# Two bodies of one condition: where TensorE's jump over the body it does not run stands

**Profile.** One profiled execution on the slowest core, in us unless ns is written; L12 is line 12 of the kernel. 1 busy time (PEld: TensorE's weight loads), 2 busy tenths in 40 slices (PEclk: granted clock), 3 DMA queues, 4 the chain that ended last, 5 costly groups with the idle time before them and its releaser, 6 DMA issues.

```text
span 262.3 us, 5045 instructions
## 1 busy us (share of the span) xinstructions
PE 231.7 (88%) x1814; PEld 179.4 (68%) x1814; DVE 205.2 (78%) x422; ACT 144.0 (55%) x288; POOL 107.8 (41%) x183
## 2 busy tenths in 40 slices
PE   6599977988997898789599999999989599899992
PEld 2479555655665566457469999999977467677782
DVE  5578998888987988975652968787999887998742
ACT  2410561379678778767659839515634617373620
POOL 8366254252436006527236091176047471840000
PEclk9887997999999999999979999999999979999999
DMA  6860000006200000012001000000000000001012
GB/s 213 339 224 2 1 1 0 2 0 216 112 0 9 0 2 5 2 18 109 2 5 37 8 0 0 2 0 2 0 0 2 2 1 2 0 0 42 0 43 77
DMA packets 3641, 9.75 MB, mean 37 GB/s; under 512 B 536, under 2 KB 920, under 8 KB 3360
## 3 DMA queue, kind: packets, MB, share of 16 engines
q1 hardware_dynamic: 3616, 9.41, 10.0%
HBM read 8.23 MB, written 1.05 MB: 35 GB/s over the span
## 4 chain that ended last, share of the span: by engine, by line
PE 69%; DVE 12%; ACT 6%; issue 5%; DMA 4%; POOL 2%; SPq 1%; DVEq 0%; POOLq 0%; ACTq 0%
PE ring L771 11%; PE ring L773 10%; PE ring L772 10%; PE ring L777 8%; PE pv L878 6%; PE ring L832 5%; PE ring L1048 4%; DVE nm L1154 4%; PE pv L1063 3%; PE psx L908 3%; PE psx L858 3%; DMA stage_b<-in_wqkv 2%; PE psx L1038 2%; ACT qstk L650 2%; DMA qstk<-stage_a 2%
## 5 line engine op out<-in xcount | busy, mean ns | idle before, releaser
L1154 DVE TENSOR_REDUCE nm<-ring 128x2 f32<-128x512 f32 x64 | 41.2, 687 | 3.2 <-PE ring L832 1.9
L589 ACT ACTIVATE ps<-psx 128x1024 f32<-128x1024 f32 x32 | 31.0, 1024 | 8.7 <-PE psx L858 8.6
L771 PE MATMUL ring<-wqkv_hi,xm_hi 128*128 128x512 f32 (+1 forms) x64 | 24.1, 377 | 0.7 <-DVE stage_b L1403 0.5
L832 PE MATMUL ring<-kstk,qstk 64*128 64x256 f32 x128 | 16.0, 324 | 9.5 <-DVE nm L1154 7.7
L579 ACT ACTIVATE xmt<-ring,mod 128x256 f32<-128x256 f32 x16 | 8.2, 562 | 26.1 <-PE ring L777 26.1
L773 PE MATMUL ring<-wqkv_hi,xm_lo 128*128 128x512 f32 (+1 forms) x64 | 22.4, 350 | 0.0
L772 PE MATMUL ring<-wqkv_lo,xm_hi 128*128 128x512 f32 (+1 forms) x64 | 22.4, 350 | 0.0
L832 PEld LDWEIGHTS ring<-kstk,qstk 64*128 64x128 f32 x128 | 10.4, 188 | 17.4 <-DVE nm L1154 11.9
L435 POOL TENSOR_TENSOR rstd<-ve,half_neg 128x2 f32<-128x2 f32 x12 | 9.1, 758 | 29.9 <-DVE ve L1123 26.7
L771 PE MATMUL ring<-xm_hi,w_sb 128*128 128x256 f32 x64 | 18.6, 291 | 0.4 <-ACT ps L688 0.4
L479 POOL TENSOR_TENSOR qn<-qk 128x512 f32<-128x512 f32 x8 | 8.2, 1046 | 25.2 <-DVE qk L1259 12.8
(11 more groups left out here) (196 smaller groups left out, 682.6 us busy)
## 6 DMA issues: line engine op xcount, KB each, us to landing
stage_a<-in_wada SPq DMA_DIRECT2D x3, 512.0 KB, 8.5
xs<-in_x SPq DMA_DIRECT2D x4, 256.0 KB, 7.5
stage_a<-in_wfc SPq DMA_DIRECT2D x1, 1024.0 KB, 4.7
stage_b<-in_wfc SPq DMA_DIRECT2D x1, 1024.0 KB, 7.4
out<-x SPq DMA_DIRECT2D x4, 256.0 KB, 2.0
stage_b<-in_wqkv SPq DMA_DIRECT2D x1, 768.0 KB, 6.2
stage_a<-in_wqkv SPq DMA_DIRECT2D x1, 768.0 KB, 4.3
row<-in_rows SPq DMA_DIRECT2D x1, 394.0 KB, 7.8
```

What stands on the lines that cost most here:

```text
L589: a.activation(ps[:, n % 4], psx[:, n % 2], ACT.Exp).then_inc(exp_done, 1)
L771: mm(dst, lhs[0], rhs[0], start=start, stop=False)
L832: last = mm(dst[par][:, qc * L:(qc + 1) * L], qstk[rows_, b % 2, p, qc * P:(qc + 1) * P], kstk[rows_, b % 2, p, :], start=True, stop=not w ...
L1154: v.tensor_reduce(nm[:, :, par, p], bank(key).rearrange("p (q n) -> p q n", q=TB), AX.X, ALU.max, negate=True).then_inc(ring_dve, 1)
```

**Starting point.**

| what | value |
|---|---|
| median of 3 runs | 264.31 us |
| the profiled execution's own time | 264.05 us |
| its span, first to last instruction | 262.3 us |
| TensorE (PE) busy | 231.7 us, 88% of the span, 1814 matmuls |
| VectorE (DVE) busy | 205.2 us, 78% |
| ScalarE (ACT) busy | 144.0 us, 55% |
| GpSimd (POOL) busy | 107.8 us, 41% |
| chain that ended last, by engine | PE 69%, DVE 12%, ACT 6%, issue 5%, DMA 4%, POOL 2% |
| mean granted TensorE clock | 0.967 of full speed |

**Computes.**

```
# block 0: 16 heads of 16, conditioned norm, an additive bias (1,1,256,256) on the scores
scores = einsum('bhqd,bhkd->bhqk', qn, kn) + attn_bias
x = x + (softmax(scores) @ v) @ Wproj.T ... * gamma1
h = gelu_tanh((ln(x) * (scale2 + 1) + shift2) @ Wfc1.T + bfc1)
x = x + (h @ Wfc2.T + bfc2) * gamma2
# block 1: 4 heads of 64, cosine similarity, rotary embedding, a boolean mask
x = softmax(where(mask, q @ k.T, -1e30)) @ v @ Wout.T + x
```

**Modification.** The rest of the list moves from behind the two bodies into both of them. `AFTER_SCORES` goes. TensorE executes the same steps in the same order; no other engine's code is touched.

```diff
 FIRST_SCORE = min(i for i, step in enumerate(ORDER) if step[0] == "max0")
-AFTER_SCORES = max(i for i, step in enumerate(ORDER) if step[0] == "score0") + 1
...
             bias_flag = nc.tensor.value_load(flag[0:1, 0:1], min_val=0, max_val=1 << 20)
             with nc.tensor.If(bias_flag == 0):
-                walk(ORDER[FIRST_SCORE:AFTER_SCORES], False)
+                walk(ORDER[FIRST_SCORE:], False)
             with nc.tensor.If(bias_flag != 0):
-                walk(ORDER[FIRST_SCORE:AFTER_SCORES], True)
-            walk(ORDER[AFTER_SCORES:], False)
+                walk(ORDER[FIRST_SCORE:], True)
```

**Predicted.** TensorE, busy 88% of the span, was taken to bound the kernel, with a taken branch pausing it mid-program. 264.05 - 3.9 (middle) + 0 (last jump) = 260.15, against the median 260.4, stated as 260.2 us; range 258.6 to 262.2.

**Outcome.** Run time went down by 1.3%.

The changed kernel took 261.16 us (median of 22 runs, 257.12 to 263.01) against 265.67 us (22 runs, 261.11 to 267.73) for the kernel before. Executions of one kernel differ by some 6 us, so the ratio is taken from the fast ones alone: 0.9867, 95% interval 0.983 to 0.9903, that is 3.5 us less (2.6 to 4.5), while the medians of all runs differ by 4.5. The gain is under 2%, and its interval is clear of no change. The profiled execution took 261.05 us with a span of 259.3 us at a mean clock of 0.967, the same clock as the one before, whose span was 262.3 us.

A forecast was written before the change was run, and what follows sets the result against it.

The forecast's parts named there:

- The jump leaves the middle: In front of normed1:0, one taken branch with 2.74 us of visible TensorE idle goes; gain with later steps 3.9 us.
- VectorE's cast: Split of xmt ahead of the first fc1: its wait takes back 0.2 us, gain 3.8; if the cast is quicker, 4.0.
- From about 134 on all engines are 3.9 us earlier in the same pattern: After the first fc1, nothing TensorE waits for is tied to absolute time, so 3.9 us should reach the end.
- The jump comes last: Behind the last matmul, the added 3.53 us branch hides behind the last addition and output transfer; cost 0.
- the 1.0 us of margin: At the end, slack left between the 3.53 us branch's end at 261.0 and the barrier's wait for SyncE until 262.0.
- Rival 1: After the middle pause, half clock stays or a wait replaces it; only 2.74 us idle goes, 261.3 us; chance 0.11.
- Rival 2: Half-clock stretch from 209.5 to 212.9 goes too, 1.5 us more gained, 258.6 us; chance 0.12.
- Rivals 3 and 4: Jump at the end shows in part, price growing with distance, 262.1 us (0.08); or in full and more (0.04).
- Rival 5: Code is laid out so that a jump stays in the middle; 264.1 us, chance 0.05.

The follow-up runs named there:

- skip60: Kernel before, jump in its old place in the middle, but over 60 filler matmuls instead of the bias steps; branch 0.37 us, median 262.51 us in 4 runs.
- skip600: Kernel before, jump in its old place, but over 600 filler matmuls instead of the bias steps; profiled once, branch 3.36 us, shift -0.60 us.
- two_end_jumps: Changed kernel plus a third false condition over 600 filler matmuls at the end; profiled once, last matmul to span end 7.95 us instead of 3.44.
- after_again: The changed kernel itself timed once more on the same chip; ratio to before 0.9885 (0.9835 to 0.9935, 12 runs).
- swap: Changed kernel with GpSimd's xbias0:3 moved behind split_w2 instead of ahead of split1:0; profiled once, shift -3.38 us, last jump 4.77 us.
- no_condition: Changed kernel with both conditions left out, TensorE walking all steps once without the bias; ratio to before 0.9943 (0.9903 to 0.9983), median 263.47 us.
- apart4: Changed kernel with GpSimd's xbias0:3 waiting for VectorE's normed1:1 rows and subtraction L511 cut into four; ratio to before 0.9882 (0.9825 to 0.9939).
- jump_dense: Changed kernel, but the full jump in the middle, right in front of fc2:1 where TensorE has no other wait; profiled once, shift from -3.42 to +3.71 us.
- apart: Changed kernel with GpSimd's xbias0:3 waiting until VectorE has written the normed1:1 rows; ratio to before 0.9852 (0.9795 to 0.9909, 6 runs).
- jump_at_wait: Changed kernel, but the full jump in the middle, in front of turn1:1.1 where TensorE waits 2.3 us on VectorE; ratio to before 0.994 (0.9902 to 0.9978).

**Why the prediction was right, and where it was not.**

The time, 261.16 against 260.2 forecast, lies in the range, and the gain of 3.5 us (2.6 to 4.5) is near the 3.9. The mechanism held, but some of the agreement is luck. The forecast started from a median of 264.31 us in 3 runs; over 22 runs it is 265.67, and 3.9 less than that is 261.8. In any two executions the low clock late in the program can add or take 1.4 us, and the two profiled ones differ by 3.0. By its steps:

- *The jump leaves the middle, 2.74 us of pause*: right, and shown by skip60 and skip600, which differ only in how much code is skipped. Full clock from 128 to 140, the wait of `value0:3.3` for L588, and the first `fc1` 3.98 us earlier came as worked out (4.1 and 3.8 to 4.0). VectorE's cast took 0.43 us, so the first `fc1` was not held by the split.
- *"From about 134 on all engines are 3.9 us earlier in the same pattern"*: this step failed. GpSimd's `xbias0:3` did not move, since it hangs on VectorE's addition of `proj0:2`, for which TensorE's part is done ahead of the old jump, while VectorE's `norm1:1` moved 2.4 us towards it (134.43 before; 132.23 less the 0.22 by which the last scores are later, 132.01). They met: 2.20 instead of 0.73 us, 3.99 down to 2.86 and back up to 3.42. I had looked at when GpSimd's work ends (133.51), for the start of L511, but not at who runs beside it. Apart from the clock, the middle gives 3.42, not 3.9.
- *The jump comes last, at 0*: right for this kernel (3.61 us, slack 4.5). That slack is what hides it is shown by two_end_jumps. But its price at the end was found between 3.41 (after_again) and 4.98 us, so the 1.0 us of margin that I gave is at times used up, as in swap.
- *Rival 1, the low clock stays*: refuted, for it went in every profile without the pause and came back in skip600 with it. The shift grows from 2.81 us at the first transpose to 3.99 at the first `fc1`; I put these 1.2 us down to full clock, less the wait for the exponential.
- *Rival 2, the other low clock goes*: not by the change. It is in the changed kernel's two profiles at about 207 and missing in those of no_condition, two_end_jumps and apart4, and in jump_dense's behind the same pause. It is worth 1.4 us. The changed kernel's own executions had mean clocks of up to 0.993, so I take it for chance by execution and not for a matter of the kernel.
- *Rivals 3 and 4*: distance does not set the price. *Rival 5*: refuted.

Much of the spread of the timings goes with this clock. The execution's time, averaged over those of two sets of runs each with the same mean granted clock: before 262.9 us at 0.972 to 0.974 (11 runs), 264.6 at 0.965 to 0.968 (6), 265.4 at 0.959 to 0.961 (12); changed 260.4 (9), 261.4 (15), 262.7 (4). At equal clock the change gives 2.5 to 3.2 us. The changed kernel's executions also had the higher clock more often, as one would expect with one low stretch less; this can make up the rest of the measured 3.5.

**What to carry to other kernels.**

In this kernel a forward jump of TensorE's sequencer past code that it has not at hand took some 3.5 us, whether 600 or 2030 matmuls were skipped, and one badly placed cost 7.1 us in all. Put the false condition's jump behind the last work, where the output's transfer covers it, or make what is skipped short. Look at a branch by its own line: the views of busy work call it "issue". When a stall of several us goes, the engines that hung on it move and those that did not stay; ask which pairs of operations now run at once, on VectorE and GpSimd above all.

**What the runs showed of the hardware that was not expected.**

- GpSimd and VectorE held each other up in some operations on SBUF. Beside GpSimd's L494 and L495 VectorE's pair at L1135 took 2.20 us, and 0.73 alone; beside L511 (4.6 us) `at_lo` took 2.14, and 0.69 alone. GpSimd paid too: L494 took 1.25 us beside VectorE's L1145, and 0.72 alone. Not every pair collides: VectorE's reciprocals and products that read PSUM kept 0.25 to 0.26 and 0.49 us beside L494 and L495 in apart, and its statistics (L1117), which read SBUF, kept 0.43 us each beside L503 in the changed kernel.
- One taken branch of TensorE took 0.37 us past 60 matmuls, 3.36 to 3.70 past 600 or more in the middle, and 3.41 to 4.98 at the end, and in one place a second pause of 2.63 us behind it.
- Half clock followed pauses of TensorE of 2.3 us and more, but not each time: the pause of 2.34 us in front of `turn1:1.1` was followed by it in eight profiles, and not in those of no_condition, two_end_jumps, apart4 and jump_dense. It also came without such a pause: at 42.3 in the kernel before no idle of the 10 us ahead was above 0.85 us, and at 53.0 in skip60 none was above 0.3. In jump_at_wait and jump_dense it lasted 6.8 us instead of 3.4 behind the jump, as it also did at 53.0 in skip60 and at 101.9 in two_end_jumps with no jump near. In jump_at_wait it cost more than the new part of the pause (1.9 against 0.9 us).
